# A fused attention and ternary feed-forward kernel: first TensorE work, orders of three batches, and two-tensor forms of the ternary values and the last division

### Which function is being tuned?

```python
# x is (8, 256, 128); reference, cut
xn = layernorm(x)
a = layernorm(xn) * ln_w + ln_b
q, k, v = (einsum('bsd,hde->bshe', a, W) + b for W, b in qkv)
scores = where(causal, einsum('bqhe,bkhe->bhqk', q, k) / 8, -inf)
z = einsum('bhqk,bkhe->bqhe', softmax(scores), v)
attn = einsum('bqhe,hed->bqd', z, W_o) + b_o
quantize = lambda W: clip(round(W / (mean(abs(W)) + 1e-5)), -1, 1)
ffn = relu(xn @ quantize(W1).T + b1) @ quantize(W2).T + b2
return x + attn + ffn
```

### What was edited?

The step lists of head and tail are reordered, the steady PLAN lists are not. The first TensorE work is no longer transpositions of the identity but products of a tile of ones, which VectorE sets; two more such fillers (wk) stand in TensorE's head. The comparison of the ternary values and the division of the last pair become operations with two tensor inputs, the second a broadcast column. Two weight transfers go ahead of batch 1's input.

```diff
@@ -45,34 +45,34 @@
 
 
 
-BUSY = (12, 5)
-PE_HEAD = ("xb:0 pr0:1 pr1:2 pr2:3 pr3:1 xn:0 s0 s1 ta:2 bo:0 pr4:3 v0:0 pr5:2 v1:1 pr6:3 s2 s3 f0:3 s4 s5 pr7:1 "
-           "v2:3 v3:3 xh+:0 f1:2 s6 s7 z0:0 pr0+:1 pr1+:2 pr2+:3 pr3+:1 xn+:0 s0+ z1:2 s1+ pr4+:3 v0+:0 pr5+:2 "
-           "v1+:1 pr6+:3 s2+ s3+ oa:2 f0+:3 z2:1 z3:0 s4+ s5+ pr7+:1 v2+:3 ob v3+:3 xh++:0 f1+:2 s6+ s7+ z0+:0 "
-           "pr0++:1 pr1++:2 pr2++:3 pr3++:1 xn++:0 s0++")
+BUSY = (20, 10)
+PE_HEAD = ("xb:0 wk5:1 pr0:0 pr1:3 xn:2 s0 s1 v0:3 pr2:1 pr3:2 v1:3 s2 v2:1 s3 pr4:3 ta:0 pr5:2 pr6:1 s4 pr7:3 "
+           "v3:0 xh+:1 f0:2 s5 wk3:0 s6 pr0+:0 bo:2 f1:1 pr1+:3 s7 xn+:0 z0:1 s0+ pr2+:3 pr3+:2 pr4+:0 s1+ "
+           "pr5+:1 z1:3 s2+ z2:2 s3+ pr6+:0 oa:3 f0+:1 s4+ z3:0 s5+ v0+:1 v1+:2 pr7+:0 ob v2+:1 v3+:2 xh++:3 "
+           "f1+:0 s6+ s7+ z0+:1 pr0++:0 pr1++:2 pr2++:3 xn++:0 pr3++:1 s0++")
 PE_PLAN = ("z1-:2 s1 pr4:3 v0:0 pr5:2 v1:1 pr6:3 s2 s3 oa-:2 f0:3 z2-:1 z3-:0 s4 s5 pr7:1 v2:3 ob- v3:3 xh+:0 "
            "f1:2 s6 s7 z0:0 pr0+:1 pr1+:2 pr2+:3 pr3+:1 xn+:0 s0+")
-PE_TAIL = ("z1-:2 s1 pr4:3 v0:1 s2 pr5:3 v1:1 s3 pr6:0 pr7:2 s4 z2-:3 s5 z3-:2 oa-:0 s6 s7 f0:3 v2:2 f1:1 v3:3 "
-           "ob- z0:1 z1:2 tw6:0 tn3:3 tw7:1 z2:0 z3:2 oa:1 ob oc")
-ACT_HEAD = ("wh0 wh1 pr0 pr1 wh2 wh3 wh4 wh5 aa xn oh pr2 e0 e1 pr3 pr4 e2 e3 pr5 pr6 e4 e5 e6 e7 f0 e8 pr7 e9 "
-            "e10 e11 xh+ f1 e12 e13 z0 pr0+ e14 pr1+ e15 xn+ pr2+ e0+ z1 e1+ pr3+ pr4+ e2+ e3+ pr5+ pr6+ e4+ e5+ "
-            "e6+ e7+ z2 z3 f0+ e8+")
+PE_TAIL = ("pr4:2 s1 z1-:3 v0:0 s2 pr5:1 pr6:0 s3 z2-:2 s4 pr7:3 s5 z3-:1 oa-:0 f0:3 s6 s7 f1:1 v1:3 v2:2 v3:1 "
+           "ob- z0:3 z1:2 tw6:1 tn3:0 tw7:3 z2:1 z3:0 oa:2 ob oc")
+ACT_HEAD = ("wh0 wh1 pr0 pr1 wh2 wh3 xn e0 e1 pr2 e2 e3 pr3 aa e4 e5 pr4 e6 e7 pr5 pr6 e8 xh+ e9 f0 pr7 e10 e11 "
+            "pr0+ e12 f1 e13 pr1+ e14 z0 xn+ e15 pr2+ oh e0+ e1+ pr3+ e2+ e3+ pr4+ z1 wh4 e4+ pr5+ e5+ e6+ pr6+ "
+            "z2 e7+ f0+ wh5 z3 e8+")
 ACT_PLAN = ("pr7- e9- e10- e11- xh f1- e12- e13- z0- pr0 e14- pr1 e15- xn pr2 e0 z1- e1 pr3 pr4 e2 e3 pr5 pr6 e4 "
             "e5 e6 e7 z2- z3- f0 e8")
-ACT_TAIL = ("pr7- e9- e10- e11- xh f1- e12- e13- z0- pr0 pr1 e14- e15- xn pr2 pr3 e0 e1 pr4 e2 e3 z1- e4 e5 pr5 "
-            "e6 e7 pr6 pr7 e8 e9 z2- e10 z3- e11 f0 e12 f1 e13 e14 e15 z0 w6 z1 w7 z2 z3")
-DVE_HEAD = ("lz nh wl0 xb wl1 m0 m1 xn th m2 te0 bo te1 m3 v0 ln+ i0 i1 m4 v1 m5 t0 i2 m6 m7 t1 t2 m8 m9 m10 i3 "
-            "v2 m11 i4 t3 xh+ m12 m13 v3 m14 i5 i6 m15 z0 t4 t5 m0+ i7 t6 m1+ xn+ z1 m2+ t7 m3+ v0+ ln++ i0+ i1+ "
-            "m4+ v1+ m5+ t0+ i2+ m6+ m7+ t1+ t2+ z2 m8+ z3 m9+ m10+ i3+ v2+ m11+ o i4+ t3+ xh++ m12+ m13+ v3+ "
-            "m14+ i5+ i6+ m15+ z0+ t4+ t5+ m0++ i7+ t6+")
+ACT_TAIL = ("pr7- e9- e10- e11- xh f1- e12- e13- z0- pr0 e14- pr1 e15- pr2 xn e0 pr3 e1 z1- pr4 e2 e3 e4 e5 pr5 "
+            "e6 e7 pr6 pr7 e8 z2- e9 z3- e10 e11 f0 f1 e12 e13 e14 e15 z0 w6 w7 z1 z2 z3")
+DVE_HEAD = ("lz nh xb wl0 wl1 m0 m1 xn v0 m2 i0 m3 ln+ v1 i1 t0 m4 m5 m6 v2 th i2 m7 te0 m8 m9 i3 t1 v3 xh+ m10 "
+            "i4 t2 m11 t3 m12 m13 i5 t4 m14 bo m15 i6 t5 m0+ xn+ m1+ i7 z0 t6 m2+ m3+ t7 i0+ te1 m4+ i1+ m5+ z1 "
+            "m6+ ln++ i2+ t0+ m7+ t1+ m8+ z2 m9+ i3+ z3 v0+ m10+ v1+ m11+ o i4+ t2+ t3+ v2+ xh++ m12+ m13+ i5+ "
+            "v3+ m14+ m15+ z0+ i6+ t4+ t5+ m0++ t6+ i7+")
 DVE_PLAN = ("m1 xn z1- m2 t7- m3 v0 ln+ i0 i1 m4 v1 m5 t0 i2 m6 m7 t1 t2 z2- m8 z3- m9 m10 i3 v2 m11 o- i4 t3 xh+ "
             "m12 m13 v3 m14 i5 i6 m15 z0 t4 t5 m0+ i7 t6")
-DVE_TAIL = ("m1 m2 t7- m3 i0 v0 m4 m5 xn i1 z1- m6 m7 t0 i2 m8 t1 i3 m9 m10 t2 m11 i4 t3 v1 z2- i5 z3- m12 t4 t5 "
-            "m13 m14 m15 i6 v2 o- v3 i7 q7 z0 n3 z1 z2 z3 o")
-POOL_HEAD = ("hs np wl2 wl3 wl4 ol wl5 p0 p1 p2 ln+ p3 xl+ p4 p5 p6 p7 h0 h1 p0+ p1+ p2+ ln++ p3+ xl++ p4+ p5+ p6+ "
-             "p7+ h0+ h1+")
+DVE_TAIL = ("m1 xn m2 t7- m3 i0 v0 m4 m5 z1- m6 i1 m7 i2 t0 m8 t1 m9 i3 m10 t2 m11 i4 t3 z2- i5 z3- t4 m12 t5 m13 "
+            "m14 v1 i6 m15 v2 v3 i7 o- q7 z0 n3 z1 z2 z3 o")
+POOL_HEAD = ("hs np wl2 wl3 p0 ln+ p1 p2 p3 xl+ p4 h0 p5 h1 p6 p7 ol p0+ p1+ wl4 ln++ wl5 p2+ p3+ h0+ xl++ p4+ p5+ "
+             "p6+ p7+ h1+")
 POOL_PLAN = ("p0 p1 p2 ln+ p3 xl+ p4 p5 p6 p7 h0 h1")
-POOL_TAIL = ("p0 p1 p2 p3 p4 p5 p6 h0 h1")
+POOL_TAIL = ("p0 p1 p2 p3 p4 p5 h0 h1 p6")
 SP_HEAD = ("d0 d1 d2 d3 d0+ st")
 SP_PLAN = ("d1- d2- d3- d0 st-")
 SP_TAIL = ("d1- d2- d3- d0 d1 d2 st- st")
@@ -246,7 +246,8 @@
         o_done = sem("o_done")
 
         pool_chain = sem("pool_chain")
-        consts = sem("consts")
+        ones_set = sem("ones_set")
+        ident_set = sem("ident_set")
         masks = sem("masks")
         w_lo_done = [sem(f"w_lo_done{n}") for n in range(len(SPLITS))]
         wo_lo_done = sem("wo_lo_done")
@@ -326,11 +327,9 @@
                 sp.dma_start(xT_cur[:, b % 2, :], xT[b]).then_inc(xT_in[b % 2], 16)
 
             sp.dma_start(x_all[:, 0:TILES, :], x_v[:, 0:TILES, :]).then_inc(x_in[0], 16)
-            for n in range(5):
+            for n in range(7):
                 load_weights(n)
             sp.dma_start(x_all[:, TILES:2 * TILES, :], x_v[:, TILES:2 * TILES, :]).then_inc(x_in[1], 16)
-            load_weights(5)
-            load_weights(6)
             sp.dma_start(w1T_raw[:, :], w1T_in).then_inc(w12_in, 16)
             sp.dma_start(w2T_raw[:, :], w2T_in).then_inc(w12_in, 16)
             load_weights(7)
@@ -365,10 +364,9 @@
         @block.gpsimd
         def _(pool):
             nc.gpsimd.memset(ident[:, :], 0.0).then_inc(pool_chain, 1)
-            nc.gpsimd.memset(ones[:, :], 1.0).then_inc(consts, 1)
             pool.wait_ge(pool_chain, 1)
             nc.gpsimd.affine_select(out=ident[:, :], in_=ident[:, :], compare_op=ALU.not_equal, fill=1.0,
-                                    base=0, pattern=[[-1, P]], channel_multiplier=1).then_inc(consts, 1)
+                                    base=0, pattern=[[-1, P]], channel_multiplier=1).then_inc(ident_set, 1)
             nc.gpsimd.memset(power[:, :], -0.5).then_inc(pool_chain, 1)
             nc.gpsimd.memset(causal[:, :], 0.0).then_inc(pool_chain, 1)
             nc.gpsimd.memset(causal_first[:, :], 0.0).then_inc(pool_chain, 1)
@@ -551,6 +549,8 @@
 
         @block.vector
         def _(dve):
+            nc.vector.memset(ones[:, :], 1.0).then_inc(ones_set, 1)
+
             def thresholds():
                 dve.wait_ge(abs_total, 1)
                 nc.vector.tensor_scalar(thr[:, :], bank("ta", 0, 0)[:, 0:2], 0.5 / (FF * D), 0.5 * EPS, ALU.mult, ALU.add)\
@@ -566,7 +566,9 @@
                     dve.wait_ge(tern_ready, 1)
                 else:
                     dve.wait_ge(dve_chain, 1)
-                nc.vector.tensor_scalar(scratch[:, :], w, nthr[:, n:n + 1], None, ALU.is_lt).then_inc(dve_chain, 1)
+                nc.vector.scalar_tensor_tensor(out=scratch[:, :], in0=w, scalar=nthr[:, n:n + 1],
+                                               in1=ones[:, 0:1].broadcast_to([P, FF]), op0=ALU.is_lt, op1=ALU.mult)\
+                    .then_inc(dve_chain, 1)
                 dve.wait_ge(dve_chain, n + 2)
                 nc.vector.scalar_tensor_tensor(out=dst, in0=w, scalar=thr[:, n:n + 1], in1=scratch[:, :],
                                                op0=ALU.is_gt, op1=ALU.subtract).then_inc(tern_ready, 1)
@@ -620,6 +622,14 @@
                 half, t = divmod(n, TILES)
                 wait(dve, v_psd, 4 * b + n + 1)
                 nc.vector.tensor_copy(v[:, t, HALF[half]], bank("v", n, b)).then_inc(v_done, 1)
+
+            def divide_on_vector(pair):
+                j = pair % NBUF
+                for h in range(2):
+                    for cols, col in ((slice(0, P), 2 + h), (slice(P, W), h)):
+                        part = ordered(pair, h)[:, cols]
+                        last = nc.vector.tensor_tensor(part, part, inv_sum[:, j, col:col + 1].broadcast_to(part.shape), ALU.mult)
+                return last
 
             def output_bias():
                 dve.wait_ge(out_bias_psd, 1)
@@ -699,7 +709,7 @@
                     output_bias()
                 elif kind == "q":
                     wait(dve, inv_ready, PAIRS * b + index + 1)
-                    divide_by_sums(nc.vector.tensor_scalar, b, index).then_inc(last_prob_ready, 1)
+                    divide_on_vector(index).then_inc(last_prob_ready, 1)
                 elif kind == "n":
                     dve.wait_ge(last_narrow_psd, 1)
                     nc.vector.tensor_copy(pT_last[:, :, :, S:W], bank("tn", index, b).rearrange("p (n h q) -> p n h q", n=2, h=2))\
@@ -711,14 +721,15 @@
 
         @block.tensor
         def _(pe):
-            pe.wait_ge(consts, 2)
-
-            def stay_busy(n):
+            pe.wait_ge(ones_set, 1)
+
+            def stay_busy(n, into):
 
                 for _ in range(n):
-                    nc.tensor.transpose(s_ps[:, 1, 1, 0:P], ident[:, :], ident[:, :])
-
-            stay_busy(BUSY[0])
```

(10 more changed lines are left out.)

### What does the profiler show before the change?

One profiled execution on the slowest core, in us unless ns is written; L12 is line 12 of the kernel. 1 busy time (PEld: TensorE's weight loads), 2 busy tenths in 40 slices (PEclk: granted clock), 3 DMA queues, 4 the chain that ended last, 5 costly groups with the idle time before them and its releaser, 6 DMA issues.

```text
span 242.2 us, 7685 instructions
## 1 busy us (share of the span) xinstructions
PE 224.9 (93%) x2651; PEld 188.4 (78%) x2651; DVE 207.0 (85%) x839; ACT 196.5 (81%) x733; POOL 182.8 (75%) x364
## 2 busy tenths in 40 slices
PE   5887938999999999999999999999999999999975
PEld 4664634889888988888887988898888888778755
DVE  2239495699999999999899999998999999999961
ACT  1396476699799979998899899997999799996840
POOL 6365566489978987889978896899689979896440
PEclk9996785899999999999999999999999999999999
DMA  5960005537355746565576655573558356758800
GB/s 168 295 189 3 3 10 124 130 69 178 88 135 131 160 86 154 145 141 124 131 155 147 138 110 125 135 180 70 141 133 164 100 148 149 156 109 182 216 19 22
DMA packets 24022, 30.66 MB, mean 127 GB/s; under 512 B 2608, under 2 KB 23088, under 8 KB 23984
## 3 DMA queue, kind: packets, MB, share of 16 engines
q1 hardware_dynamic: 23840, 30.16, 53.0%
q10 hardware_dynamic: 144, 0.02, 0.0%
HBM read 4.73 MB, written 1.05 MB: 24 GB/s over the span
## 4 chain that ended last, share of the span: by engine, by line
PE 48%; DVE 14%; POOL 13%; ACT 11%; DMA 6%; issue 3%; SPq 3%; POOLq 0%; DVEq 0%; ACTq 0%
PE s_ps L807 9%; PE m_ps L845 7%; DMA pT<-blocks 5%; PE m_ps L768 4%; ACT prob L488 4%; POOL prob L309 4%; DVE s_ps L597 4%; PE m_ps L772 3%; POOL prob L308 3%; PE m_ps L789 3%; DVE blocks L610 3%; ACT prob L490 3%; PE m_ps L849 3%; SPq L347 3%; PE m_ps L773 3%
## 5 line engine op out<-in xcount | busy, mean ns | idle before, releaser
L488 ACT ACTIVATE prob<-s_ps,neg_max 128x256 f32<-128x256 f32 x128 | 67.8, 530 | 17.4 <-DVE neg_max L597 17.3
L308 POOL TENSOR_SCALAR prob<-prob,inv_sum 128x128 f32<-128x128 f32 x126 | 47.6, 378 | 24.7 <-DVE inv_sum L604 24.6
L309 POOL TENSOR_SCALAR prob<-prob,inv_sum 128x256 f32<-128x256 f32 x126 | 61.3, 486 | 0.0
L610 DVE STREAM_TRANSPOSE blocks<-prob 128x768 f32<-128x768 f32 x62 | 58.3, 958 | 0.7
L597 DVE CUSTOM_DVE_ANT_0 s_ps<-s_ps,causal 128x256 f32<-128x256 f32 x128 | 54.2, 424 | 0.0
L490 ACT ACTIVATE prob<-s_ps,neg_max 128x128 f32<-128x128 f32 x128 | 53.7, 420 | 0.0
L807 PE MATMUL s_ps<-qk 64*64 64x128 f32 (+2 forms) x1280 | 46.7, 280 | 3.9 <-ACT prob L490 3.8
L807 PEld LDWEIGHTS s_ps<-qk 64*64 64x64 f32 x1280 | 39.5, 134 | 11.4 <-issue 8.8
L597 DVE CUSTOM_DVE_ANT_0 s_ps<-s_ps,causal_first 128x128 f32<-128x128 f32 x128 | 42.1, 329 | 0.0
L845 PE MATMUL m_ps<-pT,v 128*64 128x256 f32 x256 | 40.0, 389 | 1.9 <-DMA pT<-blocks 1.4
L477 ACT ACTIVATE qk<-m_ps,vecs 128x256 f32<-128x256 f32 x64 | 33.9, 529 | 7.6 <-PE m_ps L768 7.6
(11 more groups left out here) (124 smaller groups left out, 554.4 us busy)
## 6 DMA issues: line engine op xcount, KB each, us to landing
pT<-blocks SPq DMA_DIRECT2D x124, 192.0 KB, 3.6
xT_cur<-in_xT SPq DMA_DIRECT2D x8, 128.0 KB, 2.4
outT<-out_sb SPq DMA_DIRECT2D x8, 128.0 KB, 1.7
x_all<-in_x SPq DMA_DIRECT2D x1, 768.0 KB, 9.5
wv_raw<-in_w_v SPq DMA_DIRECT2D x2, 256.0 KB, 5.4
wo<-in_w_o SPq DMA_DIRECT2D x1, 512.0 KB, 7.6
x_all<-in_x SPq DMA_DIRECT2D x2, 128.0 KB, 3.8
wq_raw<-in_w_q SPq DMA_DIRECT2D x2, 128.0 KB, 2.7
```

The lines of the kernel that those rows point to most:

```text
L308: op(first, first, inv_sum[:, j, 2 + h:3 + h], 0.0, ALU.mult, ALU.add)
L309: last = op(later, later, inv_sum[:, j, h:h + 1], 0.0, ALU.mult, ALU.add)
L488: nc.scalar.activation(later, s_ps[:, pair % 2, h, 0:S].rearrange("p (g j k) -> p g j k", g=TILES, j=QT), ACT.Exp, bias=neg_max[:, j, h:h ...
L610: nc.vector.transpose(blocks[:, duo, :, n, :, :], prob[:, pair % NBUF, :, :, :, :] .rearrange("p h j g k -> p (j g) h k")).then_inc(turned, 1)
```

### How fast was the old version?

| | |
|---|---|
| median of 3 runs | 242.15 us (241.74 to 244.84) |
| profiled execution: time, span | 243.99 us, 242.2 us |
| busy share PE, DVE, ACT, POOL | 93%, 85%, 81%, 75% |
| first scores on TensorE (L807) | 14.77 us |
| first exponential on ScalarE (L488) | 18.25 us |
| granted TensorE clock, 18 to 24, 24 to 30, 30 to 36, 36 to 42, 42 to 48 us | 0.70, 0.73, 0.84, 0.50, 0.81 |

### What happened to the run time?

Run time went down by 3.5%.

| | before | after |
|---|---|---|
| median (us) | 241.94 (4 runs, 241.63 to 244.84) | 234.01 (4 runs, 233.71 to 234.76) |
| ratio, 95% interval | | 0.9651 [0.9574, 0.9729] |
| span of the profiled execution (us) | 242.2 | 232.1 |

The kernel became 3.5% faster, by 7.9 us at the medians. The profiled execution of before was one of its longer ones (243.99 us), so the two traces lie 10.1 us apart.

A forecast was written before the change was run, and what follows sets the result against it. The prediction took the head, where no engine is full, as bound by waits that its order sets. Savings of 4, 4.5, 1 and 1.3 us sum to about 10.8 us, giving 231.5 us, with 225.5 to 237.5 as range.

The forecast's parts named there:

- The start: Ahead of VectorE's first scores: two projection pairs instead of four and TensorE kept fed bring first maxima near 11.5 us, 4 us earlier.
- The middle: Between 16 and 48 us: weight preparation, bias and ternary values moved back return half of VectorE's 8.8 us idle time, 4.5 us.
- The ternary values: Comparison in the head that took 1.97 us, against 0.69 for a two-tensor subtraction of the same shape: 1 us saved.
- The end: Last division, on the chain: two-tensor operations save about 1.3 us of its four parts; the last batch's new order counts nothing.
- The rival: Batch 1: moved weight parts delay value products, TensorE idles, its clock falls, steady part begins later; about 248 us; slower: 0.05.

### Why was the prediction right, and where its steps were not?

**The main cause.** The kernel became faster because of the new order of the first two batches: it lets the softmax of batch 0 run on instead of halting at its third pair (the exponentials of the second and the third pair start 8.7 us apart before, 3.7 after). With that order put back, together with the order of the first transfers, and all else of the change kept, the kernel took 242.81 us, 0.9951 [0.9903, 1.0] of the kernel before in the same set, where the whole change stands at 0.9651; the two exponentials were 8.5 us apart again. That the transfers' order had no part in it is argued from the traces, not shown. The forecast, 231.5 us with 225.5 to 237.5 as range, holds the measured 234.01; of the 10.8 us that it summed, 7.9 came at the medians. Its cause, waits in the head that a new order removes, was right; its terms were not.

**The start, 4 us: mis-sized.** The step was that with two pairs ahead of the first scores instead of four, and a TensorE kept fed, the first maxima come at 11.5 us. They came at 14.89, 0.9 us earlier than before. The faster rate was there (projections start 0.44 us apart, before 0.85). Left out was that fillers stand in the same queue as the work: the first transposition waited from 5.58 to 8.25 us behind them, and the first projection from 9.29 to 11.81. With 17 fillers ahead instead of 35 the kernel took 230.68 us, the rate was the same, and the first maxima came at 10.29. So the surplus fillers cost time, 3.6 us at the last exponential by the two traces, but only about 1.2 us by the ratios of one set of runs (0.9505 against the 0.9553 of a run with 35 fillers that differs from the kernel after in the last division's form alone); they are not what the gain comes from. Whether the new order would do as well with the old transpositions as fillers was not tried.

**The middle, half of 8.8 us: too small, and given back in part.** The step was that half of VectorE's 8.8 us of idle time between 16 and 48 us comes back. The lead of the exponentials over the kernel before grew from 2.5 us at the first pair to 12.8 at the seventh, and fell to 8.4 by the end of batch 1. The sum for the first two batches, 8.9 us at the last exponential of the two traces, is near the 9.5 forecast (4, 4.5 and 1), but by luck, through two errors that cancel: 0.9 us at the first maxima instead of 4, and 8 us behind them instead of 5.5. The reasons named were weight preparation on ScalarE, and bias and ternary values ahead of the first value product. The first reason shows in the traces as far as the first exponential, which now starts 0.9 us behind the first maxima instead of 2.4. The bias alone, moved behind the scores of batch 0 in the kernel before, saved nothing (245.08 us, 1.0025 [0.9966, 1.0085]): it won 3.9 us and gave them back where it then stood. Moving the scores of the third and fourth pair ahead of projections and value products that nothing waited for yet, again in the kernel before, saved 1.25% (240.14 us, 0.9875 [0.9782, 0.9968]). What shares the other moves have, ScalarE's preparation among them, was not tried. That the loss in batch 1 comes from the weight preparation and the bias that now stand there is argued from the trace, not shown.

**The ternary values, 1 us for the two-tensor form: wrong.** The step compared a comparison of 1.97 us with a two-tensor subtraction of 0.69 and credited the form. Both forms are slow beside a GpSimd subtraction and fast away from one: in the old order the new form took 2.63 us, in the new order 0.74 (and 1.02 for the second matrix, whose start still overlaps the end of a subtraction); the old form took 0.49 us in the kernel before when GpSimd was idle. The order keeps them apart. Beside the comparison of 0.74 us and the two-tensor operation that follows it, it is GpSimd that slows: two parts of a division took 0.76 and 0.91 us there, and 0.36 and 0.47 right behind.

**The end, 1.3 us for the form and nothing for the order: right size, wrong cause.** The step was that the last division's four parts take 1.3 us less in the two-tensor form, and that the last batch's new order is worth nothing. The stretch from the last exponential to the end shrank from 14.6 to 13.4 us. With the old form and the new order (232.37 us, 0.9553 [0.9466, 0.9641]) it was 13.3 and the four parts took 0.99 us; with the new form and the old order (237.52 us, 0.9753 [0.9658, 0.9848]) it was 16.5 and they took 2.90. The slow parts of before ran beside GpSimd's work on the high and low parts of the hidden layer; GpSimd's timeline of before shows it:

```profile
228.76 0.62 POOL L440 CAST hT_hi<-hT 128x512 fp32r<-128x512 f32 x1
229.46 1.38 POOL L442 TENSOR_TENSOR hT_lo<-hT,hT_hi 128x512 fp32r<-128x512 f32 x1
230.79 0.60 POOL L440 CAST hT_hi<-hT 128x512 fp32r<-128x512 f32 x1
```

VectorE's first two parts had started ahead of the subtraction (228.99 and 229.38) and took 0.47 and 0.27 us on the chain; the equal parts that followed, from 229.72 to 231.55, took 1.20 beside the subtraction and 0.63 beside the cast. The first part too ran beside a cast; with the old form and the new order, away from that work, it took 0.28 us. The new order has GpSimd do all of this before its last division. The Trainium skill (SBUF — State Buffer, "Who interferes with whom") says that a VectorE operation in a two-port mode, such as a plain tensor_scalar may take, and one with two SBUF inputs both contend with a GpSimd operation that reads SBUF; the traces agree, with 2.57 and 2.90 us for the four parts beside it and 0.99 and 1.08 away from it.

**The rival, 248 us because batch 1's weight parts hold TensorE back:** its mechanism may be seen in the lead that falls by 4.4 us from the seventh pair of batch 0 to the end of batch 1, but the lead stays at 8.4.

### What carries over to other kernels?

When an operation on VectorE takes several times what its twin takes, look first at what GpSimd does in that very stretch: here the order of the two engines was worth more than the form of the instruction, and only a run with the form put back alone could tell them apart. Fillers for TensorE's clock are paid for in its queue, so count them against the time at which the real input arrives. In a list-driven pipeline, ask of each step who waits for it next, and put the scores that feed the slowest chain ahead of products that nobody needs yet; moving an expensive step alone may only move its cost.

### What did the runs show of the hardware that was not expected?

Sixteen one-column products are followed by half-rate products, though TensorE hardly stood idle. From TensorE's timeline of the kernel after:

```profile
30.98 0.38 PE L783 MATMUL m_ps<-x2T_hi,wq_lo 128*128 128x256 f32 x1 [0.30 <-POOL x2T_lo L428]
...
31.67 0.28 PE L785 MATMUL m_ps<-x2T_lo,wk_hi 128*128 128x256 f32 x1
31.79 1.84 PE L891 MATMUL m_ps<-vecs,wo 128*128 128x1 f32 x16
...
34.56 0.41 PE L785 MATMUL m_ps<-x2T_lo,wq_hi 128*128 128x256 f32 x1
```

The same product takes 0.28 us ahead of them and 0.41 behind, and starts 0.21 us behind its neighbour instead of 0.12; the granted clock of 30 to 36 us is 0.83, of 36 to 42 us 0.89, where the stretches around show 1.00. The same follows in the kernel before with the bias moved, there with a wait of 1.19 us between. In the kernel before itself, two projections right behind the same products still ran at the full rate (0.59 us for the second, which started at 19.92), and the half rate came behind a wait of 1.68 us. So the one-column products are not shown to be the cause; they were not tried by themselves.

The granted clock does not show the slow first stretch at all: in the kernel before, 8 to 12 us, projections start 0.85 us apart, and the row reads 1.00 (its column behind the five engines):

```profile
8.00:12.00 4.00, 3.68 (x9) 2.96 (x10) 0.86 (x2) 0.84 (x2) 0.40 (x1) 1.00 0.98 351
```

The starts of equal products tell the rate there; from 13.60 us they stand 0.43 apart.
